# Router chain first in the experts stage, next scores from unit 24 in even steps, last query copies behind an exp pair in odd steps

### What does this kernel compute?

```python
# cross attention, per sequence: q from the 64 latents, k and v from context and latents
probs = softmax(q @ k.T)          # 64 x (1601 + 64), 16 heads; masked in the second layer
x = x + (probs @ v) @ Wo

# experts block
x1 = n1 + attention(n1)           # n1 = rmsnorm(x), 4 heads of 32
xf = rmsnorm(x1) * g2
rw = softmax(xf @ Wr.T + expert_bias)           # 8 experts
best, place = top_k(rw, 2);  w = softmax(best)
x = x + x1 + shared(xf) + sum(w_e * expert_e(xf) for the 2 experts of a token)
# each expert: (silu(xf @ w1.T) * (xf @ w3.T)) @ w2.T
```

### Which lines change?

In the attention, the bank of unit u is turned by three places in odd steps, so that the banks follow each other over the step boundary; even steps issue the next step's scores 0, 1 and 2 in units 24, 25 and 26, odd steps still all three in unit 26. The last of the four query items is taken by ScalarE and VectorE one unit later than the others.

In the experts block the logits are made from the transposed `u` before its normalisation, and VectorE multiplies them by the row's factor `r1`. The chain up to the two best values stands ahead of the low part of the activations and of hidden product 0; the rest of it stands behind hidden product 1. The load of the SiLU table moves from the softmax to behind the router's second exp.

```diff
+    def slot(u, par):
+        return (u + (RING - 1) * par) % RING
+    def user_before(u, par):
+        return u - RING if u >= RING else LAST - (slot(LAST, 1 - par) - slot(u, par)) % RING - STEPS
-    HOLD = 2
+    HOLD = (0, 2)
+    def taken(at, u):
+        late = ("q", Q_ITEMS - 1)
+        return [x for x in at.items.get(u - LAG - 1, []) if x == late] + [x for x in at.items.get(u - LAG, []) if x != late]
...
-                    elif at.has_next and u > LAST - AHEAD + HOLD:
+                    elif at.has_next and u > LAST - AHEAD + HOLD[at.par]:
                         k = u + AHEAD - STEPS
-                        for k in range(0 if k == HOLD else k, k + 1):
+                        for k in range(0 if k == HOLD[at.par] else k, k + 1):
                             scores(k, at.npar, at.half + STEPS, at.n, at.ni)
...
-                    for item in at.items.get(u - LAG, []):     # ScalarE and VectorE
+                    for item in taken(at, u):
```

```diff
# TensorE, experts block
-                keep_clock(pe, slot[1], ident, 28)
+                for g in range(GROUPS):
+                    pe.wait_ge(x1_ready, g + 1)
+                    for t in range(g * GT, (g + 1) * GT):
+                        ins = pe.transpose(slot[0][:, t * P:(t + 1) * P], u[:, t, :], ident[:, :])
+                    ins.then_inc(u_turned, 1)
+                keep_clock(pe, slot[1], ident, 8)
+                pe.wait_ge(uT_ready, GROUPS)
+                for t in range(NT):
+                    ins = pe.matmul(slot[2][:, t * NE:(t + 1) * NE], xfT[:, t * P:(t + 1) * P], WT[:, VR, DK:WR], start=True, stop=True)
+                ins.then_inc(lg_made, 1)
+                keep_clock(pe, slot[1], ident, 12)
                 pe.wait_ge(xf_ready, 1)
...
-                    if e == 0:
-                        pe.wait_ge(xfT_ready, 2)
-                        for t in range(NT):
-                            ins = pe.matmul(slot[3][...], xfT[...], WT[:, VR, DK:WR], start=True, stop=True)
-                        ins.then_inc(lg_made, 1)
# ScalarE
-                    if g == GROUPS - 1:                         # in exps(g)
-                        act.activation(warm[:, :], ident[:, 0:1], ACT.Silu)
...
+                for g in range(GROUPS):
+                    act.wait_ge(u_turned, g + 1)
+                    act.activation(xfT[...], slot[0][...], ACT.Copy, scale=vec[:, 1:2]).then_inc(uT_ready, 1)
+                act.wait_ge(rw_less, 1)
+                act.activation(rw[:, :, :], lg[:, :, :], ACT.Exp).then_inc(rw_exp, 1)
                 act.wait_ge(xf_turned, 1)
                 ...                                             # xf_hi, two halves
-                for c in range(2):
-                    act.wait_ge(xf_lo_ready, c + 1)
-                    act.activation(xfT[...], psum[:, 6 + c, :], ACT.Copy, scale=vec[:, 1:2]).then_inc(xfT_ready, 1)
+                act.wait_ge(top_less, 1)
+                act.activation(col[1][:, :], col[0][:, :], ACT.Exp).then_inc(top_exp, 1)
+                act.activation(warm[:, :], ident[:, 0:1], ACT.Silu)
...
-                        act.wait_ge(rw_less, 1)                 # at e == 2
-                        act.activation(rw[:, :, :], lg[:, :, :], ACT.Exp).then_inc(rw_exp, 1)
-                        act.wait_ge(top_less, 1)
-                        act.activation(col[1][:, :], col[0][:, :], ACT.Exp).then_inc(top_exp, 1)
# VectorE, the order of its work
-  xf_lo, hidden(0), logits + bias, max, subtract, hidden(1), sum, reciprocal, multiply, 8 x max, 8 x max_index, best difference, rest of the router
+  logits * r1, + bias, max, subtract, sum, reciprocal, multiply, 8 x max, best difference, xf_lo, hidden(0), hidden(1), 8 x max_index, rest of the router
```

More of the change, by code:

```diff
@@ L593, in attention_loop @@
     part_high, sum_parted, vo_parted = sem("part_high"), sem("sum_parted"), sem("vo_parted")
-    def user_before(u):
-        return u - RING if u >= RING else LAST - (LAST - u) % RING - STEPS
+    def slot(u, par):
+        return (u + (RING - 1) * par) % RING
+    def user_before(u, par):
+        return u - RING if u >= RING else LAST - (slot(LAST, 1 - par) - slot(u, par)) % RING - STEPS
     score = [psum[:, k, :] for k in range(RING)]
@@ L842, in scores @@
                     pe.wait_ge(xT_low[par], (i + 1) * 16)
-                if not (isinstance(half, int) and half + user_before(u) < 0):
-                    pe.wait_ge(p_lo_ready, half + user_before(u) + 1)
+                if not (isinstance(half, int) and half + user_before(u, par) < 0):
+                    pe.wait_ge(p_lo_ready, half + user_before(u, par) + 1)
                 if j == KT:
@@ L849, in scores @@
                     rows = slice(L * par, L * par + L)
-                    halves = [(score[u % RING][L * k:L * k + L, :].rearrange("p (c k) -> p c k", k=P),
+                    halves = [(score[slot(u, par)][L * k:L * k + L, :].rearrange("p (c k) -> p c k", k=P),
                                slice(k * NC_ // 2, (k + 1) * NC_ // 2)) for k in range(2)]
@@ L861, in scores @@
                 k_hi, k_lo = xT_hi[par][:, j * P:(j + 1) * P], xT_lo[par][:, j * P:(j + 1) * P]
-                out = score[u % RING].rearrange("p (c k) -> p c k", k=P)
+                out = score[slot(u, par)].rearrange("p (c k) -> p c k", k=P)
                 pe.matmul(out, k_hi, q_hi[0][par][:, chunks, :], start=True, stop=False)
@@ L867, in products @@
             def products(u, at):
-                j, r = u // 2, u % RING
+                j, r = u // 2, slot(u, at.par)
                 pe.wait_ge(p_lo_ready, at.half + u + 1)
@@ L1019, in probabilities @@
                 if not (at.first and at.par == 0 and u < RING):
-                    act.wait_ge(pv_done, at.half + user_before(u) + 1)
+                    act.wait_ge(pv_done, at.half + user_before(u, at.par) + 1)
                 act.activation(p_hi[r][rows, :], score[r][rows, :], ACT.Exp, scale=SCORE_UNIT, **bias).then_inc(p_hi_ready, 1)
@@ L1267, in body @@
                         context_stats(v, wait_alone, at.b + 3, at.npar, at.ni + 1, part)
-                    for item in at.items.get(u - LAG, []):
+                    for item in taken(at, u):
                         if item[0] == "out":
@@ L1655, in expert_block @@
         pT_ready_v = sem("pT_ready_v")
-        (xf_ready, xf_turned, xfT_ready, lg_made, lg_read, rw_less, rw_exp, top_less, top_exp, comb_ready) = (
-            sem(n) for n in ("xf_ready", "xf_turned", "xfT_ready", "lg_made", "lg_read", "rw_less", "rw_exp", "top_less", "top_exp", "comb_ready"))
+        (xf_ready, xf_turned, lg_made, lg_read, rw_less, rw_exp, top_less, top_exp, comb_ready) = (
+            sem(n) for n in ("xf_ready", "xf_turned", "lg_made", "lg_read", "rw_less", "rw_exp", "top_less", "top_exp", "comb_ready"))
         (up_made, gated_made, silu_ready, hid_ready, down_made, added, res_ready) = (
             sem(n) for n in ("up_made", "gated_made", "silu_ready", "hid_ready", "down_made", "added", "res_ready"))
+        u_turned, uT_ready = sem("u_turned"), sem("uT_ready")
         W_hi_ready, W_lo_ready, xf_hi_ready, xf_lo_ready, hid_hi_ready, hid_lo_ready = (
@@ L1810, in down @@
                     pe.wait_ge(hid_lo_ready, e + 1)
-                    if e == 1:
+                    if e == 0:
                         pe.wait_ge(lg_read, 1)
@@ L1830, in _ @@
                     expert(slot[1], GATED + e, gated_made)
-                    if e == 0:
-                        pe.wait_ge(xfT_ready, 2)
-                        for t in range(NT):
-                            ins = pe.matmul(slot[3][:, t * NE:(t + 1) * NE], xfT[:, t * P:(t + 1) * P], WT[:, VR, DK:WR], start=True, stop=True)
-                        ins.then_inc(lg_made, 1)
-                    elif e >= LATE:
+                    if e >= LATE:
                         down(e - LATE)
@@ L1875, in _ @@
                     act.activation(heads_outT[g][:, :], psum[:, 4 + g, :], ACT.Copy).then_inc(ho_ready, 1)
+                for g in range(GROUPS):
+                    act.wait_ge(u_turned, g + 1)
+                    act.activation(xfT[:, g * GT * P:(g + 1) * GT * P], slot[0][:, g * GT * P:(g + 1) * GT * P], ACT.Copy, scale=vec[:, 1:2]).then_inc(uT_ready, 1)
+                act.wait_ge(rw_less, 1)
+                act.activation(rw[:, :, :], lg[:, :, :], ACT.Exp).then_inc(rw_exp, 1)
                 act.wait_ge(xf_turned, 1)
@@ L1878, in _ @@
                     act.activation(xf_hi[:, 512 * c:512 * c + 512], psum[:, 6 + c, :], ACT.Copy, scale=vec[:, 1:2]).then_inc(xf_hi_ready, 1)
-                for c in range(2):
-                    act.wait_ge(xf_lo_ready, c + 1)
-                    act.activation(xfT[:, 512 * c:512 * c + 512], psum[:, 6 + c, :], ACT.Copy, scale=vec[:, 1:2]).then_inc(xfT_ready, 1)
+                act.wait_ge(top_less, 1)
+                act.activation(col[1][:, :], col[0][:, :], ACT.Exp).then_inc(top_exp, 1)
+                act.activation(warm[:, :], ident[:, 0:1], ACT.Silu)
```

(14 more changed lines are left out.)

### What does the profiler show before the change?

How to read it: one execution, slowest core, us unless ns; L and a number is a source line. 1 busy time by engine, 2 the same in 40 slices (tenths; PEclk the granted TensorE clock), 3 DMA queues, 4 the chain that set the end, 5 groups by cost and what they waited for, 6 DMA issues and landing times. The chain is left out here.

```text
span 2065.6 us, 34989 instructions
## 1 busy us (share of the span) xinstructions
PE 1914.6 (93%) x12326; PEld 1037.9 (50%) x12326; DVE 1682.6 (81%) x3999; ACT 1250.5 (61%) x2237; POOL 898.2 (43%) x951
## 2 busy tenths in 40 slices
PE   7899999999999999899788999999999999998786
PEld 6444544444454544433656545454545454544585
DVE  6889889889989896699666788879797978786657
ACT  4466666665757666444244676867777777776312
POOL 5576565666666652088231424333232323232004
PEclk9899999999999999989998999999999999999898
DMA  4332222222222220132104011211121111110100
GB/s 140 89 105 65 70 67 68 67 68 68 73 73 68 51 67 1 48 115 89 40 1 126 14 38 39 50 39 38 39 59 36 41 39 39 38 30 1 29 1 10
DMA packets 148854, 110.53 MB, mean 54 GB/s; under 512 B 120892, under 2 KB 136232, under 8 KB 148680
## 3 DMA queue, kind: packets, MB, share of 16 engines
q1 hardware_dynamic: 148680, 108.31, 18.8%
HBM read 65.15 MB, written 14.29 MB: 38 GB/s over the span
## 5 line engine op out<-in xcount | busy, mean ns | idle before, releaser
L1260 DVE TENSOR_TENSOR x_p_lo<-x_psum,x_p_hi 128x512 f16<-128x512 f32 (+1 forms) x864 | 583.9, 682 | 110.6 <-ACT x_psum L1022 109.8
L1021 ACT ACTIVATE x_p_hi<-x_psum 128x512 f16<-128x512 f32 (+1 forms) x448 | 268.2, 599 | 260.3 <-PE x_psum L865 210.3
L1021 ACT ACTIVATE x_p_hi<-x_psum,x_bcol 128x512 f16<-128x512 f32 (+1 forms) x416 | 289.7, 696 | 153.9 <-PE x_psum L865 151.9
L891 PE MATMUL x_psum<-x_p_hi,x_x_both 128*128 128x512 f16 (+1 forms) x832 | 317.1, 381 | 30.4 <-DVE x_p_lo L1260 29.5
L863 PE MATMUL x_psum<-x_q,x_xT_both 128*128 128x512 f16 x832 | 316.3, 380 | 3.0 <-DMA x_q<-x_shift_rows 3.0
L892 PE MATMUL x_psum<-x_p_lo,x_x_both 128*128 128x512 f16 (+1 forms) x832 | 315.7, 379 | 0.0
L893 PE MATMUL x_psum<-x_p_hi,x_x_both 128*128 128x512 f16 (+1 forms) x832 | 315.6, 379 | 0.0
L865 PE MATMUL x_psum<-x_q,x_xT_both 128*128 128x512 f16 x832 | 315.6, 379 | 0.0
L864 PE MATMUL x_psum<-x_q,x_xT_both 128*128 128x512 f16 x832 | 315.6, 379 | 0.0
L1199 DVE CUSTOM_DVE_ANT_0 x_junk<-x_psum,x_brow 128x512 bf16<-128x512 f32 (+2 forms) x512 | 279.3, 584 | 8.8 <-PE x_psum L942 6.7
L1202 DVE TENSOR_REDUCE x_mx<-x_psum 128x1 f32<-128x512 f32 (+2 forms) x512 | 276.6, 583 | 2.2 <-PE x_psum L942 1.1
(11 more groups left out here) (486 smaller groups left out, 3609.8 us busy)
## 6 DMA issues: line engine op xcount, KB each, us to landing
x_x_both<-context_rows SPq DMA_DIRECT2D x32, 832.0 KB, 5.3
context_rows<-x_x SPq DMA_DIRECT2D x16, 832.0 KB, 3.5
x_raw<-in_ctx SPq DMA_DIRECT2D x16, 768.0 KB
ssm_c_row<-ssm_bc_rows SPq DMA_DIRECT2D x16, 512.0 KB, 4.2
ssm_b_wide<-ssm_bc_rows SPq DMA_DIRECT2D x7, 512.0 KB, 3.5
x_mrow<-in_mask_BxS_bk SPq DMA_DIRECT2D x16, 200.1 KB
x_Wkv<-in_L_xattn_Wkv SPq DMA_DIRECT2D x4, 512.0 KB, 5.3
x_xT_both<-context_rows SPq DMA_TRANSPOSE x96, 4.0
```

What stands on the lines that cost most here:

```text
L891: pe.matmul(out, v_hi, p_hi[r][rows, :], start=start, stop=False)
L1021: act.activation(p_hi[r][rows, :], score[r][rows, :], ACT.Exp, scale=SCORE_UNIT, **bias).then_inc(p_hi_ready, 1)
L1260: v.tensor_tensor(p_lo[r][rows, :], score[r][rows, :], p_hi[r][rows, :], ALU.subtract).then_inc(p_lo_ready, 1)
```

### How fast was the old version?

| | |
|---|---|
| time, median of 3 (lowest to highest) | 2066.84 us (2066.36 to 2074.07) |
| profiled execution: time, span | 2067.51 us, 2065.6 us |
| mean granted clock of TensorE | 0.973 |
| busy: TensorE, VectorE, ScalarE, GpSimd | 1914.6, 1682.6, 1250.5, 898.2 us |
| first attention loop | about 72 to 868 us of the span |
| experts stage | 987 to 1084 us |
| second attention loop | about 1144 to 1911 us |

### What was expected?

TensorE was taken to bound both attention layers. Savings of 6 + 5.5 + 5.2 + 1 + 1.3 = 19 us, of which some 17 were trusted, gave 2050 us, range 2043 to 2058.

### What happened to the run time?

About level: a run takes 0.49% less time than it did.

| | before | after |
|---|---|---|
| time, median | 2068.94 us (6 runs) | 2059.03 us (2056.95 to 2061.93, 6 runs) |
| ratio to before, 95% interval | | 0.9951 (0.9936 to 0.9966) |
| profiled execution, span | 2065.6 us | 2057.9 us |

The change takes about 10 us off. The forecast was 2050 us with a range of 2043 to 2058, so the time lies just above the range. To see where the time went, the stages are measured from the first instruction of VectorE in each of them, and the attention steps from the first product of unit 26 (line 875 before, 883 after) to the next such one; between two of these marks both kernels do the same work.

What follows compares the result with a forecast made beforehand.

Steps and rivals of the forecast that it cites:

- Early scores in even steps fill the idle 0.47 us at unit 24 and save 6 us.: Attention loops: next step's scores issued at unit 24 of 16 even steps, 0.4 us each, about 6 us saved.
- The strongest way to end slower: the second score of an even step waits for the last low part.: Attention step boundary: turned score banks cost 0.5 us in 14 steps; with two other risks 2072 us; slower: chance 0.03.
- The late query copies take the wait at unit 6 away; unit 7 takes some back; 5.5 us.: Odd attention steps making queries: exp pair of unit 6 goes first, removing 0.66 us waits; net 0.4 us for 14 steps.
- The router ahead of the experts: third hidden product 5.2 us earlier; 1 us less at a low clock; 1.3 us for the table load; 7.5 us.: Experts stage: router chain moved ahead ends TensorE's 5.20 us idle; low clock after it goes; table load leaves the softmax.
- A shifted query row lands too late, and the clock falls as the experts start.: Slower case's other risks: query row misses unit 24, later low activations drop the experts' clock; 2072 us in all, chance 0.03.

### Why was the prediction too low?

The kernel went from 2068.94 to 2059.03 us, where 2050 us were forecast, in a range that ended at 2058 us. Main cause: turning the score banks by three places in odd steps, which the early scores need, costs TensorE 0.7 us in each of the 14 even steps that follow an odd one, and the scores that it lets go earlier do not earn this back. With the turned banks alone the kernel took 1.0044 of the time before (+9 us), with banks and early scores 1.005 (+10 us), and the whole change without both 0.9906 (-19 us, 2049.60 us), against 0.9951 with them.

- **"Early scores in even steps fill the idle 0.47 us at unit 24 and save 6 us."** This step failed, in its sign: banks and early scores together made the kernel 10 us slower (1.005). The idle time went, as said, in the 14 even steps that had it (16 were counted). What was overlooked is that ScalarE waits too: with the turned banks the exp of unit 1 in an even step uses the f16 buffer of unit 26, so it starts only when the last product of unit 26 is done (1.62 us behind the start of the exp ahead of it, where it was 0.52 us). In the first layer TensorE loses 0.08 us by it at unit 1, 0.44 us at unit 2 and about 0.2 us behind them, in the second 0.24 us at unit 1 and 0.43 us at unit 2. The early scores give such a step 0.64 us back. But a second cost lies behind the next boundary: in the first layer VectorE needs 5.3 us from the last output item to the low part of unit 1, and a set of scores moved in front of that item takes 0.65 us of TensorE's work out of this stretch, so its wait at unit 1 grows from 0.92 to 1.55 us in six odd steps. There, filling an idle slot with work taken from the stretch behind it moved the idle time. In the second layer the odd steps lose 0.2 us, for which no cause is shown.
- **"The strongest way to end slower: the second score of an even step waits for the last low part."** The boundary was the right one, and 0.7 us a step came where 0.5 us were named. The waiter was ScalarE's exp and not the score, which was issued without a wait, and the cost should have stood in the sum: 14 steps of 0.7 us are 10 us. No run turns the score banks and leaves the f16 copies in their old places, so whether that would avoid the wait is open.
- **"The late query copies take the wait at unit 6 away; unit 7 takes some back; 5.5 us."** Right in kind, sized too small: alone they gave 0.69 us in each odd step of the first layer and 0.59 us in the second, ratio 0.9957, 9 us (the wait itself was 0.52 us in the first layer and 0.66 us in the second). ScalarE is ahead enough by then that unit 7 loses nothing, and the units behind it lose 0.2 us in the second layer.
- **"The router ahead of the experts: third hidden product 5.2 us earlier; 1 us less at a low clock; 1.3 us for the table load; 7.5 us."** The stage took 90.02 us instead of 98.47 us, 8.45 us less, so the sum held, in part by luck. The part ahead of the second normalisation gave 3.6 us, in which the clock stayed up; from there to `xf` 0.84 us were lost, as one small VectorE operation took 1.01 us instead of 0.17 us; from `xf` on the third hidden product came 4.15 us earlier (a pair of small VectorE operations took 2.24 us where it had taken 0.36 us); and the rest of the loop, which started at the low clock before, gave 1.54 us. The 3.6 us are not a sure gain: in the kernel with the same experts block and the late query copies, but without turned banks and early scores, the clock fell in that part and it took 39.89 us, longer than the 38.83 us before. How much of it the table load gave stays open.
- **"A shifted query row lands too late, and the clock falls as the experts start."** Neither was seen. The clock did fall, in steps 5 and 7 of the first attention, each time behind the longer wait at unit 1, for 1.6 us each; without those two falls the profiled execution (2059.59 us) would have been in the range, with the same step of the forecast wrong. The clock fell there also in one step with turned banks and early scores alone, and, the first step apart, in none of the kernels without early scores.

That the kernel without banks and early scores took 2049.60 us, the time that was forecast for the whole change, is luck: the forecast had 6 us for them, and the late copies and the experts stage gave more than their terms.

### What carries over to other kernels?

When buffers are renamed to let one producer go earlier, list the new previous user of each buffer for every engine that touches it: the producer's wait may get shorter while another engine's gets longer. Work that is pulled forward into an idle slot can leave a hole where it came from, as it did here in the first layer; look which engine's chain was hidden under it. Several small changes to one loop are best timed one by one: here 9 us gained by the late query copies and 10 us lost by the turned banks and early scores showed up as nothing.

### What did the runs show of the hardware?

Small VectorE operations became long here while GpSimd ran an elementwise operation on SBUF. A 128x64 pair took 0.36 us before, with GpSimd idle, and 2.24 us after, while GpSimd worked on the low part of the hidden product. The pair before and after, and GpSimd after:

```profile
1049.13 0.36 DVE L1996 TENSOR_TENSOR moe_eq<-moe_numberf,moe_placef 128x64 f32<-128x64 f32 x2
```

```profile
1044.01 2.24 DVE L2010 TENSOR_TENSOR moe_eq<-moe_numberf,moe_placef 128x64 f32<-128x64 f32 x2
```

```profile
1041.82 4.21 POOL L1710 TENSOR_TENSOR moe_hid_lo<-moe_hid,moe_hid_hi 128x1024 f16<-128x1024 f32 x2 [13.30 <-ACT moe_hid_hi L1904]
```

GpSimd's row ended at 1046.0 us, the pair at 1046.2 us. The same is in the statistics chain that sets the wait at unit 1, in the kernel before, where an operation on 13 columns takes 1.22 us, where the shortest of its neighbours of the same size take 0.17 us, while GpSimd adds heads (L759):

```profile
609.08 1.22 DVE L259 SCALAR_TENSOR_TENSOR x_xmean<-x_xd,x_xstats 128x13 f32<-128x13 f32 x1
```

The Trainium skill, page "SBUF — State Buffer", section "Who interferes with whom", says that a VectorE instruction with two SBUF inputs contends with a GpSimd instruction that reads SBUF, that the port pair they share is an exclusive lock, and that the order of issue decides who is blocked. The two rows agree: each has two SBUF inputs and a GpSimd operation under way.

The time of the attention steps repeats to 0.02 us between kernels and runs in nearly all steps, so a step table shows 0.04 us a step, where the interval of a whole time is some 3 us to either side. What does vary is the clock: the start of the kernel up to the first mark took from 120.8 to 127.1 us in the eight profiles, of nearly the same code, with 17.1 us of it at the half clock in the shortest and 27.3 us in the longest.
